# Two-layer sequence model, one core: feed-forward units of four blocks, and a scan of 512 steps over 530 ticks

**Trace summary.** The page is one execution under the profiler, slowest core; times in us unless marked ns, Lnnn a source line. Parts: engine busy times, 40 slices in busy tenths (PEclk is TensorE's granted clock), DMA queues, the critical chain, the costliest instruction groups (busy, mean ns, idle before and its releaser), DMA issues. The chain is left out here.

```text
span 1997.5 us, 27594 instructions
## 1 busy us (share of the span) xinstructions
PE 1806.2 (90%) x9472; PEld 1146.6 (57%) x9472; DVE 1413.9 (71%) x1793; ACT 986.8 (49%) x1671; POOL 1276.6 (64%) x987
## 2 busy tenths in 40 slices
PE   7899897789998899988999889988998899999997
PEld 5566664557865564554554555554555455556785
DVE  2524425243339999898997999799998999994333
ACT  5444253465445655655556455645554545443212
POOL 4444531346328997787986998777987888882111
PEclk9999999899999999999999999999999999999999
DMA  6433422658657787677675776676775566864552
GB/s 232 140 120 100 130 74 75 238 184 300 257 211 250 279 286 255 218 262 258 237 242 208 265 275 219 226 230 213 259 271 215 207 246 248 274 224 154 192 199 88
DMA packets 132923, 427.34 MB, mean 214 GB/s; under 512 B 29200, under 2 KB 35984, under 8 KB 116016
## 3 DMA queue, kind: packets, MB, share of 16 engines
q1 hardware_dynamic: 132784, 425.59, 61.1%
HBM read 356.34 MB, written 69.21 MB: 213 GB/s over the span
## 5 line engine op out<-in xcount | busy, mean ns | idle before, releaser
L1710 POOL TENSOR_TENSOR h_times_c<-h_states,c_rep 128x512 f32<-128x512 f32 x512 | 668.9, 1319 | 169.3 <-PE scan_y L1310 123.3
L1467 ACT ACTIVATE decay<-delta_on_states,a_neg 128x512 f32<-128x512 f32 x512 | 354.1, 692 | 452.0 <-DVE h_states L1614 430.9
L1564 DVE TENSOR_TENSOR x<-x,y_or_aux 128x512 f32<-128x512 f32 x256 | 173.8, 679 | 211.2 <-PE y_or_aux L86 211.1
L1676 POOL TENSOR_TENSOR h_lo<-silu_in_h_lo,h_hi 128x512 fp32r<-128x512 f32 x128 | 166.3, 1299 | 241.2 <-ACT h_hi L1377 240.7
L1301 PE MATMUL du_spread<-stack,selectors 96*128 96x512 bf16 x512 | 202.6, 396 | 81.6 <-DVE d_b L1594 59.7
L1594 DVE TENSOR_TENSOR d_b<-du_spread,b_rep 128x512 f32<-128x512 f32 x384 | 255.3, 665 | 3.0 <-PE du_spread L1301 3.0
L84 PE MATMUL y_or_aux<-h_hi,w 128*128 128x512 f32 x512 | 241.6, 472 | 15.0 <-ACT b_rep L1432 6.6
L84 PE MATMUL gate<-x_hi,w 128*128 128x512 f32 x512 | 243.8, 476 | 11.6 <-DVE w L1547 7.0
L1614 DVE TENSOR_TENSOR_SCAN h_states<-decay,h_last,d_b 128x512 f32<-128x512 f32 x192 | 245.3, 1278 | 8.9 <-ACT decay L1467 4.2
L84 PE MATMUL up<-x_hi,w 128*128 128x512 f32 x512 | 245.4, 479 | 0.0
L1614 DVE TENSOR_TENSOR_SCAN h_states<-decay,d_b 128x512 f32<-128x512 f32 x192 | 233.7, 1217 | 12.9 <-ACT decay L1467 8.3
(11 more groups left out here) (173 smaller groups left out, 3116.9 us busy)
## 6 DMA issues: line engine op xcount, KB each, us to landing
delta_on_states<-delta SPq DMA_DIRECT2D x256, 512.0 KB, 5.1
w<-w_split SPq DMA_DIRECT2D x112, 1024.0 KB, 6.8
w<-w_split SPq DMA_DIRECT2D x112, 512.0 KB, 6.3
w_split<-w_presplit_hi_lo SPq DMA_DIRECT2D x32, 512.0 KB, 3.5
w_split<-w SPq DMA_DIRECT2D x16, 1024.0 KB, 6.4
w_presplit_hi_lo<-in_w13b SPq DMA_DIRECT2D x32, 256.0 KB, 4.0
h_times_c<-in_w13a SPq DMA_DIRECT2D x16, 512.0 KB, 4.4
w_split<-w SPq DMA_DIRECT2D x16, 512.0 KB, 6.6
```

Of the source, the lines that this page charges most:

```text
L1467: act.activation(da[:, s % ND], dring[:, s % NR], ACT.Exp, scale=a[:, column(s):column(s) + 1]).then_inc(s_da, 1)
L1564: dve.tensor_tensor(xt, xt, bank[:, :], ALU.add).then_inc(s_bank, 1)
L1676: pool.tensor_tensor(hl[:, idx % 4], sg[:, idx % 4], hh[:, idx % 4].bitcast(F32), ALU.subtract).then_inc(s_hl, 1)
L1710: pool.tensor_tensor(hc[:, s % NC_], hs[:, s % NH], crep[:, tile_of(s // SPO) % 2], ALU.mult).then_inc(s_hc, 1)
```

**Starting point.**

| | before |
|---|---|
| median of the runs | 1999.05 us |
| profiled execution: its own time / its span | 1999.33 us / 1997.5 us |
| TensorE busy | 1806.2 us (90%) |
| VectorE busy | 1413.9 us (71%) |
| GpSimd busy | 1276.6 us (64%) |
| ScalarE busy | 986.8 us (49%) |
| stretch 740 to 1000 us: TensorE / VectorE / GpSimd busy | 233.0 / 239.5 / 214.8 of 260 us |
| VectorE waits in 740 to 1700 us for the sum of a down product / for an up product | 30.5 / 19.8 us |
| load of half a megabyte of weights, issue to landing | 6.3 us |

**Reference program.**

```python
# feed-forward, first layer; the transform is folded into W2
hidden = jax.nn.silu(x @ W1.T) * (x @ W3.T)
out = fwht(hidden) @ W2.T
...
# selective scan, 512 tokens, 512 features x 32 states
dA = jnp.exp(delta_t[:, :, None] * A[None])
dBu = (delta_t * u_t)[:, :, None] * B_t[:, None, :]
h = dA * h + dBu
y_t = jnp.einsum('bdn,bn->bd', h, C_t)
...
# feed-forward, second layer
silu(h @ w_gate.T) * (h @ w_up.T) @ w_down.T
```

**Change tried.** A unit has four blocks and 24 ticks. The partial sum of an output part `m` then runs over four blocks in two neighbouring ticks, and VectorE adds once for four blocks. The ring of gate and up weights has two slots instead of three, and each slot is loaded in two halves (gate, up); the down weights are stored and loaded by output part. After the fourth unit of the first pass (unit 3) and after the very last unit, the down products stand alone in eight ticks, in four PSUM banks. `step_at` spreads the 512 scan steps over 530 ticks from tick 124. The ticks of norms, preparation and weight splitting are set anew.

```diff
-HC = 2
+HC = 4
...
-PIECES = 3 * KD
+PIECES = 6 * HC
...
-SCAN_TICK = 134
-LAST_TICK = 2 * NT * PER_PASS + PIECES + 16
+SCAN_TICK, SCAN_SPAN = 124, 530
+LAST_TICK = 2 * NT * PER_PASS + 24
+ALONE = (UNITS, LAST_UNIT + 1)
+DOWN_PIECES = [(m, part) for m in range(KD) for part in range(HC // 2)]
...
+for u_ in range(LAST_UNIT + 2):
+    t_ = PIECES * u_
+    if u_ in ALONE:
+        down_at_ = list(range(2 * KD))
+        order_ = sorted(DOWN_PIECES, key=lambda d: d[1])
+    else:
+        down_at_ = [4 * m + 2 + part for m, part in DOWN_PIECES]
+        order_ = DOWN_PIECES
+    if u_:
+        for pos_, d_ in zip(down_at_, order_):
+            put(t_ + pos_, "down", u_ - 1, d_)
+    if u_ <= LAST_UNIT:
+        for i_, pos_ in enumerate(pos for pos in range(PIECES) if pos not in down_at_):
+            put(t_ + pos_, "gate_up", u_, i_)
...
+def bank_of(name, key):
+    if name == "down":
+        return key[1] if key[0] + 1 in ALONE else 0
...
+def step_at(tick):
+    n = tick - SCAN_TICK
...
+    s = n * STEPS // SCAN_SPAN
+    return s if n == 0 or (n - 1) * STEPS // SCAN_SPAN < s else NO_STEP
...
-    W13, W2 = 3, 4
+    W13, RH = 2, 6
...
-        w2 = p.sb("w2", [P, W2, 2, D], F32R)
+        w2 = p.sb("w2", [P, KD, HC, 2, P], F32R)
...
+                def w13_load(idx, branch):
+                    sp.wait_ge((s_g, s_u)[branch], idx - W13 + 1)
...
+                    sp.dma_start(w13[:, idx % W13, branch].bitcast(F32), w13x[layer, c, branch])\
+                      .then_inc(s_in13[branch][idx % W13], 16)
+                def w2_load(unit, m):
+                    sp.wait_ge(s_y, KD * (unit - 1 - (unit == UNITS)) + m + 1)
...
+                    sp.dma_start(w2[:, m].bitcast(F32), w2x[layer, unit % UNITS, m]).then_inc(s_in2[m], 16)
...
                 for tick in range(FIRST_TICK, LAST_TICK):
-                    s = tick - SCAN_TICK
+                    s = step_at(tick)
```

More of the change, by code:

```diff
@@ L816, with put @@
 FIRST_TICK = -24
-SCAN_TICK = 134
-LAST_TICK = 2 * NT * PER_PASS + PIECES + 16
+SCAN_TICK, SCAN_SPAN = 124, 530
+LAST_TICK = 2 * NT * PER_PASS + 24
+ALONE = (UNITS, LAST_UNIT + 1)
+DOWN_PIECES = [(m, part) for m in range(KD) for part in range(HC // 2)]
+PIECE_AT, GATE_END, UP_END, DOWN_END = {}, {}, {}, {}
+def put(tick, kind, unit, which):
+    PIECE_AT[tick] = kind, unit, which
+    if kind == "down":
+        if which[1] == HC // 2 - 1:
+            DOWN_END[unit, which[0]] = tick
+    elif which % 4 == 1:
+        GATE_END[HC * unit + which // 4] = tick
+    elif which % 4 == 3:
+        UP_END[HC * unit + which // 4] = tick
+for u_ in range(LAST_UNIT + 2):
[12 more added lines that the diff above has]
+            put(t_ + pos_, "gate_up", u_, i_)
+ADD_AT = {tick: key for key, tick in DOWN_END.items()}
 NORM_TILE = (2, 3, 0, 1, 0, 2, 3, 1, 0, 2, 1, 3, 2, 3)
-NORM_TICK = (16, 28, 109, 205, 271, 301, 397, 460, 493, 526, 589, 658, 685, 781)
-NORM_GAP = (0, 0, 0, 3, 0, 3, 3, 0, 3, 3, 3, 0, 3, 0)
 NORM_SCRATCH = (1, 1, 0, 1, 1, 0, 1, 1, 0, 0, 1, 1, 0, 0)
 PASSES_BEFORE_NORM = (0, 0, 1, 2, 2, 3, 4, 4, 5, 5, 6, 6, 7, 7)
-NORM_WIDE = (2, 2, 2, 1, 1, 1, 1, 2, 1, 1, 1, 2, 2, 2)
+NORM_WIDE = (2, 2, 2, 1, 1, 1, 1, 1, 1, 1, 1, 2, 2, 2)
 NORM_BEFORE_FFN = (None, None, 0, 1, 4, 7, 9, 11)
@@ L831 @@
 ZERO_MEAN = NORM_BEFORE_SCAN + NORM_AT_END
-WITH_MEAN = [e for e in range(len(NORM_TICK)) if e not in ZERO_MEAN]
+WITH_MEAN = [e for e in range(len(NORM_TILE)) if e not in ZERO_MEAN]
 PASS_BEFORE = {e: p for es, first in ((NORM_BEFORE_SCAN, 0), (NORM_AT_END, NT)) for p, e in enumerate(es, first)}
[L834 to L840, removed]
+MEAN_PARTS_TICK = {0: 9, 1: 16, 4: 269, 7: 449, 9: 537, 11: 662}
+MEAN_TICK = {0: 9, 1: 16, 4: 273, 7: 453, 9: 541, 11: 662}
+VAR_PARTS_TICK = (12, 19, 105, 209, 281, 305, 401, 461, 497, 549, 593, 665, 689, 777)
+VAR_TICK = (12, 19, 105, 211, 283, 307, 403, 465, 499, 551, 595, 665, 691, 777)
+SPLIT_TICK = (FIRST_TICK, 36, 163, 282, 374, 469, 556, 667)
+RANK_TICK = (108, 216, 312, 408)
+DT_TICK = ((110, 116, 118, 120), (221, 225, 229, 233), (317, 321, 325, 329), (413, 417, 421, 425))
+STATES_TICK = ((112, 114), (234, 236), (330, 332), (426, 428))
+SOFT_TICK = (((111, (0,)), (121, (1, 2, 3))), ((234, (0, 1, 2, 3)),), ((330, (0, 1, 2, 3)),), ((426, (0, 1, 2, 3)),))
+PARTS_TICK = ((113, 129, 137, 145), (236, 244, 252, 260), (332, 340, 348, 356), (428, 435, 442, 449))
+PARTS_STEPS = (0, 1, 2, 1, 3, 5, 6, 8)
+PARTS_STEPS_FIRST = (0, 0, 1, 1, 1, 2, 3, 5)
 PRE_TICK = tuple(8 + 22 * i for i in range(NC))
@@ L845, in at_tick, with at_tick_by_m @@
     return {tick: i for i, tick in enumerate(ticks)}
-def at_tick_by_m(ticks):
-    return {tick: (t, m) for t, row in enumerate(ticks) for m, tick in enumerate(row)}
+def at_tick_by_m(ticks, step=None):
+    return {tick + (0 if step is None else (PARTS_STEPS if t or m else PARTS_STEPS_FIRST)[step]): (t, m)
+            for t, row in enumerate(ticks) for m, tick in enumerate(row)}
 def stretch(start, width):
     return [start + k // width for k in range(KD)]
-SQUARE_DELAY, VAR_DELAY = {1: 3, 2: 1}, {1: 9, 2: 3}
@@ L857 @@
[L857 to L861, removed]
-VAR_PARTS_AT, VAR_AT = at_tick(VAR_PARTS_TICK), at_tick(VAR_TICK)
[L863 to L874, removed]
+MEAN_PARTS_AT = {tick: e for e, tick in MEAN_PARTS_TICK.items()}
@@ new lines @@
+MEAN_AT = {tick: e for e, tick in MEAN_TICK.items()}
+VAR_PARTS_AT, VAR_AT = at_tick(VAR_PARTS_TICK), at_tick(VAR_TICK)
+CENTRE_AT, SQUARE_AT, SCALE_AT, FIRST_SQUARE = {}, {}, {}, {}
+for e_, w_ in enumerate(NORM_WIDE):
+    if e_ in ZERO_MEAN:
+        squares_ = [DOWN_END[PASS_BEFORE[e_] * UNITS + UNITS - 1, k] + 1 for k in range(KD)]
+    else:
+        squares_ = stretch(MEAN_TICK[e_] + 3 - w_ + (w_ == 1), w_)
+        for k_, tick_ in enumerate(stretch(MEAN_TICK[e_] + 1, w_)):
+            CENTRE_AT.setdefault(tick_, []).append((e_, k_))
+    FIRST_SQUARE[e_] = squares_[0]
+    for k_, tick_ in enumerate(squares_):
+        SQUARE_AT.setdefault(tick_, []).append((e_, k_))
+    for k_, tick_ in enumerate(stretch(VAR_TICK[e_] + 1, w_)):
+        SCALE_AT.setdefault(tick_, []).append((e_, k_))
@@ L875 @@
+SCALE_TICK_END = {e: VAR_TICK[e] + 1 + (KD - 1) // w for e, w in enumerate(NORM_WIDE)}
 SPLIT_AT = {b_ + k_: (p_, k_) for p_, b_ in enumerate(SPLIT_TICK) if p_ for k_ in range(KD)}
@@ L878 @@
 STATES_AT = at_tick_by_m(STATES_TICK)
-PARTS_AT = at_tick_by_m(PARTS_TICK)
+SIZE_AT, INPUT_AT, HIGH_AT, DELTA_STORE_AT, REST_AT, MID_AT, LOW_AT, PARTS_STORE_AT = (
+    at_tick_by_m(PARTS_TICK, step) for step in range(8))
 SOFT_AT = {tick: (t_, ms) for t_, row in enumerate(SOFT_TICK) for tick, ms in row}
 PRE_AT = at_tick(PRE_TICK)
-SCALE_TICK_END = {e: VAR_TICK[e] + 1 + (KD - 1) // w for e, (b, g, w) in enumerate(NORMS)}
-PARTS_BEFORE_NORM = [sum(tick < b - 2 for row in PARTS_TICK for tick in row) for b in NORM_TICK]
-EXP_TANH = "exp_and_others"
[L889 to L897, removed]
+TANH_AT, HIDDEN_AT, H_SPLIT_AT = ({tick + n: idx for idx, tick in ends.items()}
+                                  for ends, n in ((GATE_END, 1), (UP_END, 1), (UP_END, 2)))
+W13_HIGH_AT = {UP_END[idx - 2] + 1: idx for idx in range(2, NC)}
+RAW13_AT = {tick + 2: idx + 2 for tick, idx in W13_HIGH_AT.items() if idx + 2 < NC}
+RAW13_AT.update({-8: 2, -2: 3})
+W13_STORE_AT = {tick + 3: idx for tick, idx in W13_HIGH_AT.items()}
+W13_STORE_AT.update({-8: 0, -2: 1})
+W13_LOAD_AT = {}
+W2_LOAD_AT = {}
+for idx_ in range(NC, CHUNKS):
+    for branch_, ends_ in enumerate((GATE_END, UP_END)):
+        W13_LOAD_AT.setdefault(ends_[idx_ - 2] + 1, []).append((idx_, branch_))
+for u_ in range(UNITS, LAST_UNIT + 1):
+    for m_ in range(KD):
+        W2_LOAD_AT.setdefault(DOWN_END[u_ - 1 - (u_ == UNITS), m_] + 1, []).append((u_, m_))
+PARTS_BEFORE_NORM = [sum(low < FIRST_SQUARE[e] for low in LOW_AT) for e in range(len(NORM_TILE))]
+EXP_TANH = "exp_and_others"
+def bank_of(name, key):
+    if name == "down":
+        return key[1] if key[0] + 1 in ALONE else 0
+    return 3 if name in ("mean_parts", "mean", "var_parts", "var") and key == NORM_AFTER_SCAN[-1] else 0
+TURN, TURNS = {}, [0, 0, 0, 0]
 for tick_ in range(FIRST_TICK, LAST_TICK):
@@ L900 @@
         if tick_ in at_:
-            TURN[name_, at_[tick_]] = len(TURN)
-    if down_at(tick_):
-        TURN["down", down_at(tick_)] = len(TURN)
+            b_ = bank_of(name_, at_[tick_])
+            TURN[name_, at_[tick_]] = TURNS[b_]
+            TURNS[b_] += 1
+    if tick_ in ADD_AT:
+        b_ = bank_of("down", ADD_AT[tick_])
+        TURN["down", ADD_AT[tick_]] = TURNS[b_]
+        TURNS[b_] += 1
+def step_at(tick):
+    n = tick - SCAN_TICK
+    if n < 0:
+        return n
+    if n >= SCAN_SPAN:
+        return n - SCAN_SPAN + STEPS
+    s = n * STEPS // SCAN_SPAN
+    return s if n == 0 or (n - 1) * STEPS // SCAN_SPAN < s else NO_STEP
 def tile_of(o):
@@ L1000, in trunk_phase @@
         s_const, s_a, s_cm, s_keep = (p.sem(n) for n in ("scan_const_in", "a_ready", "sum_weights_ready", "keep_ready"))
```

(116 more changed lines are left out.)

176 lines of the change are left out of this document (92 added, 84 removed).

**Effect.** New time over old: 0.9825, so faster.

The changed kernel takes 1962.99 us, the median of six runs (1955.79 to 1967.63), against 1998.21 us before on the same chip: a ratio of 0.9825 (95% interval 0.9802 to 0.9848), 35 us less. A second series of five runs gave 0.9819 (0.9792 to 0.9846). The forecast was 74 us less.

The account below looks back on a forecast made before the run. The prediction took VectorE to bound the scan and TensorE the rest. Savings of 54 us in the scan, 25 us outside and 4 us at the end, together 83, less 9 us for handovers, gave 1999 - 83 + 9 = 1925 us, range 1885 to 1968.

Parts of the forecast that it names:

- halved additions: In the scan: units of four blocks cut VectorE's additions from 256 to 128, 0.113 us per tick, 60 us over 530 ticks.
- 18 ticks more beside it: Inside the scan: 18 extra feed-forward ticks give VectorE back 18 x 0.34 = 6 us of work.
- outside the scan, 18 ticks fewer: Outside the scan, where TensorE bounds: 18 feed-forward ticks leave, saving 18 x 1.42 = 25 us.
- four partial sums at the end: At the kernel's end: the sums no longer wait for one another's addition, four times about 1 us, 4 us saved.
- tighter handovers: Two weight slots instead of three in the first pass and a shorter run-up to the scan: 9 us lost, an estimate.
- VectorE bounds the scan, TensorE has slack: In the scan: VectorE sets the pace at 2.35 us a step; TensorE needs an estimated 1.9 to 2.0 of it.
- The strongest way to a slower kernel: Last two blocks of each unit: 128 handovers could each expose about 1.4 us, some 175 us, ending at 2091 us; slower: 0.07.

Follow-up runs that it names:

- the second profile of the changed kernel: The changed kernel, unaltered, run again beside the kernel with the old scan clock: 1960.34 us, ratio 0.9819, scan 1177.4 us.

**Why the time fell by 35 us and not by 74.**

**The main cause.** The kernel became faster because VectorE, the busiest engine of the scan before the change (1124.9 of 1202 us), has half the additions of down products to do. With the four-block units alone, the scan still at one step in each of 512 ticks, the kernel took 0.9861 of the time before, 28 us less. VectorE's busy time in the scan then fell by 43 and 39 us in two profiles, its idle time rose by 5 and 4 us, and the scan took 1164.6 and 1166.7 us where it took 1202.1 us before. So the gain of the units lies in less work of VectorE and not in less waiting. Spreading the 512 steps over 530 ticks gave the other 8 us (0.9819), though the intervals of the two ratios overlap a little. That VectorE's work is on the path was also shown by adding to it: one more operation behind each addition raised its busy time in the scan by 101 us and the scan by 79 us.

The terms of the forecast beside what two pairs of profiles showed, in us. Each pair is a kernel with the four-block units alone and the changed kernel; the first pair is of two series, the second of one:

| | forecast | first pair | second pair |
|---|---|---|---|
| scan, halved additions | -60 (58 in 512 ticks) | -37.5 | -35.4 |
| scan, 18 ticks more beside it | +6 | +20.0 | +10.7 |
| outside the scan, 18 ticks fewer | -25 | -27.2 | -23.5 |
| four partial sums at the end; measured: all behind the last product by C, four-block units alone | -4 | +2.9 | +2.8 |
| tighter handovers; measured: all before the first product by C, four-block units alone | +9 | +10.1 | +3.5 |
| sum | -74 | -31.7 | -41.9 |

**"VectorE bounds the scan, TensorE has slack": right for VectorE, but TensorE had less slack than that.** The forecast let every microsecond of VectorE's work count fully and TensorE's not at all, as it estimated TensorE at 1.9 to 2.0 of the 2.35 us of a step. The trace of before has 1092.6 us of busy TensorE in the scan, 2.13 us a step, against 2.20 of VectorE, and the changed kernel 2.15 against 2.12 us of 2.31: TensorE is now the busier one (its busy time is partly modelled). When VectorE's work was added to, 78% of it showed, and 82% against the second profile of the changed kernel. When 352 matmuls were left out of the down products in the scan, about 80 us of TensorE's time from start to start, 20 us showed, and 13 us against the second profile; the lower clock granted then may hide a part. The engines hand work to each other in every tick, and each holds the path for some of the time.

**"The halved additions save 60 us": the direction was right, the size was not.** This is the first step that failed. The forecast took 0.675 us for an addition, the mean of its row, and let all of it reach the end. Consecutive VectorE instructions overlap in the trace. Before the change one addition starts at 801.13 us and the instruction behind it at 801.74, so this addition costs 0.61 us:

```profile
801.13 0.69 DVE L1564 TENSOR_TENSOR x<-x,y_or_aux 128x512 f32<-128x512 f32 x1 [0.96 <-PE y_or_aux L86]
801.74 1.22 DVE L1614 TENSOR_TENSOR_SCAN h_states<-decay,d_b_by_pool 128x512 f32<-128x512 f32 x1
```

Over the 171 additions in the scan before, the next instruction starts 0.59 us behind on average (0.57 to 0.62). The Trainium skill, Vector Engine (DVE) Microarchitecture Reference, section "Measured stream behaviour on trn2", gives about 1.04 ns per column and 75 ns per instruction after overlap, an estimate of 0.61 us for 512 columns; the trace agrees with its 0.61 us here and 0.59 us on average.

With one scan step in each of its 512 ticks, the scan holds 86 additions fewer (85 where there were 171), at 0.59 us 51 us of work; the forecast had 512 x 0.113 = 58 us. VectorE's busy time fell by less, 43 and 39 us, as other work took longer: the scale of the norms, 32 operations, took 38.1 us in both profiles where it took 33.2; most of the rest is less overlap. Of these 43 and 39 us, 38 and 35 showed in the scan. So this term alone is some 20 us short of the forecast.

**"18 more feed-forward ticks inside the scan cost 6 us, and save 25 us outside": the second step that failed.** Outside it held: the new clock saved 12.4 us before the scan and 11.1 us behind it in the second pair. Inside, those ticks cost 10.7 us in one pair of profiles and 20.0 us in the other. The forecast put them down to VectorE's work, 18 x 0.34 us. But VectorE's busy time did not grow with them (1081.5 and 1085.6 us without, 1084.0 and 1079.7 with); its idle time did, from 82 and 81 to 101 and 98 us, most of it in waits at the additions for the sum of a down product (16 and 17 us without, 35 and 33 with). What did grow is TensorE's work in the scan, by some 120 matmuls, 27 us at 0.227 us from start to start. So the 18 ticks showed as waits for TensorE, whose time the forecast put at nothing; why one pair has 10.7 and the other 20.0 us was not settled. A half to three quarters of what the clock saved outside was given back inside.

**"9 us for tighter handovers": about right before the scan, but the scan was missed.** Before the first product by C, where the scan begins, the four-block units cost 3.5 and 10.1 us. In the scan VectorE's idle time rose by 24 us in all, from 77 to 101: by 4 to 5 with the four-block units, by the rest with the new clock. Its waits moved already with the units: for the sums of down products and the up product they fell from 54 to 17 and 19 us, while those for the spread input, the decay and tanh rose from 15 to 58 and 54 us. The idle time gathers where norm and preparation of a tile of the scan fall: in ticks 216 to 240 VectorE did 49 us of work in 70.2 us, before in 59.9. One meeting seen in the trace is a rank product (`x` times `w_rank_b_c`, from which the step sizes come) one tick behind the norm's last scale: TensorE waits 4.4 us for VectorE, is granted half its clock (0.51, its 1.2 GHz level) in the 7 us from 791 to 798, ScalarE waits 7.9 us for the product with the decays behind it, and VectorE then idles 6.1 us. With the rank product moved four ticks later the kernel was no faster (0.9857): VectorE still idled 5.3 us there. The rank product then stood right behind the addition that frees its bank, and started 0.1 us after that addition had ended; the trace names no releaser. So these idle times are shown; what lets them rise and what they cost in all is not settled.

**"The four partial sums at the end save 4 us": this did not come.** With the four-block units alone the time behind the last product by C was 200.0 us, before 197.2. The trace before has 3.1 us of TensorE's waits for additions behind the scan, so there was less to gain than four times 1 us; why the stretch did not shorten even by that stays open.

**The strongest way to a slower kernel did not come.** The two blocks that close a unit without a down product between gate and up were feared to expose 1.4 us in each of 128 handovers. In the scan of the changed kernel, VectorE waited 13.4 us for tanh and TensorE 2.8 us for silu. The two-slot ring of weights cost TensorE no wait in the scan either.

**What to carry to other kernels.**

Price work taken from the engine that sets the pace by the distance between starts, not by the mean duration in its row, and expect a part of it not to reach the end: here 60 us were forecast, 51 us are 86 additions between starts, and 35 to 38 us came. Before calling the second engine slack, divide its busy time by the steps: 2.13 us against 2.20 us leaves little. Work moved into the shadow of another engine is not free when every tick joins the engines by semaphores; price it on both of them. If a rare step that shares a bank is moved, look at what it stands behind in that bank.

**What the runs showed of the hardware.**

The added VectorE operation with both operands in SBUF took 1294 ns on average in the scan (676 at the least, 3877 at the most), where the addition with one operand in PSUM took 676 ns at the same shape, in the same kernel. The source view of the added operation (duration min/median/max ns over the whole execution):

```profile
L1654 DVE TENSOR_TENSOR spare<-w_rank_b_c x128: 676/1056/3877, 431.2 to 2036.7; 128x512 bf16<-128x512 f32 x128
```

The addition in the rows of VectorE of the same kernel (busy us, mean ns | idle before):

```profile
L1648 DVE TENSOR_TENSOR x<-x,y_or_aux 128x512 f32<-128x512 f32 x88 | 59.5, 676 | 23.8 <-PE y_or_aux L86 23.6
```

The Trainium skill, SBUF — State Buffer, section "Who interferes with whom", says that a VectorE instruction with two SBUF inputs contends with a GpSimd instruction that reads SBUF, and that one with at most one, outside the modes with two ports, does not. The trace agrees: GpSimd is busy 82% of that stretch (1035.74 of 1264 us). Of the 128 added operations, 31 met no GpSimd instruction in the trace, and each of these took 0.68 or 0.69 us; the 97 that overlapped one took 1.35 us on average. One of either kind:

```profile
1866.77 0.69 DVE L1654 TENSOR_TENSOR spare<-w_rank_b_c 128x512 bf16<-128x512 f32 x1
...
702.28 3.88 DVE L1654 TENSOR_TENSOR spare<-w_rank_b_c 128x512 bf16<-128x512 f32 x1
```

Beside the second, GpSimd ran without a gap from 701.76 to 705.61 us. So an addition out of PSUM is the cheap kind, and the added operation was a dearer load than the addition it stood for.

TensorE was granted less when it was emptier: without the third pass of the down products the mean clock of the execution was 0.964, against 0.974 and 0.979 in two profiles of the changed kernel. The same holds over all executions: 0.962 to 0.969 in four, against 0.974 to 0.983 in eleven.
